# An attention phase whose engines each get their own order of a pair's steps

**Profiler page.** The page is one execution under the profiler, slowest core; times in us unless marked ns, Lnnn a source line. Parts: engine busy times, 40 slices in busy tenths (PEclk is TensorE's granted clock), DMA queues, the critical chain, the costliest instruction groups (busy, mean ns, idle before and its releaser), DMA issues. The chain is left out here.

```text
span 743.1 us, 16221 instructions
## 1 busy us (share of the span) xinstructions
PE 576.2 (78%) x6417; PEld 408.1 (55%) x6417; DVE 474.8 (64%) x1278; ACT 356.0 (48%) x705; POOL 278.1 (37%) x277
## 2 busy tenths in 40 slices
PE   1477876878768764699999997768788889748998
PEld 1457765666656653377677774233343344424886
DVE  3437476575754643755888878788788898512443
ACT  1365454655546431576666653112244444543554
POOL 3536255362553312024666555214244443430000
PEclk9777999999999995699999998588899999966998
DMA  6400000000000001000000000000000000000112
GB/s 211 167 1 1 1 2 1 2 2 1 2 1 1 2 1 43 0 1 1 1 1 2 1 1 0 2 1 3 2 3 3 2 3 3 1 0 1 67 77 86
DMA packets 2811, 13.03 MB, mean 18 GB/s; under 512 B 304, under 2 KB 560, under 8 KB 2352
## 3 DMA queue, kind: packets, MB, share of 16 engines
q1 hardware_dynamic: 2736, 11.99, 4.3%
HBM read 7.80 MB, written 4.19 MB: 16 GB/s over the span
## 5 line engine op out<-in xcount | busy, mean ns | idle before, releaser
L880 PEld LDWEIGHTS banks<-pack,f_mid 128*128 128x128 f32 x512 | 66.6, 192 | 26.8 <-issue 25.8
L870 PE MATMUL banks<-f_hnT,pack 128*128 128x512 f32 x128 | 67.4, 611 | 2.5 <-ACT f_hnT L1101 2.5
L880 PE MATMUL banks<-pack,f_mid 128*128 128x128 f32 x512 | 68.0, 276 | 0.0
L928 PE MATMUL banks<-f_pT,select 128*128 128x512 bf16 x128 | 48.0, 431 | 20.1 <-DVE f_mid L1435 12.9
L1435 DVE TENSOR_TENSOR f_mid<-banks,XA 128x512 f32<-128x512 f32 x86 | 55.2, 683 | 12.7 <-PE banks L928 12.2
L1081 ACT ACTIVATE f_mid<-banks,pack 128x512 f32<-128x512 f32 x64 | 43.8, 685 | 32.6 <-PE banks L870 30.2
L1654 DVE TENSOR_TENSOR H<-XA,Y 128x128 f32<-128x128 f32 x64 | 23.8, 372 | 37.2 <-ACT Y L1621 37.2
L1621 ACT ACTIVATE Y<-banks,r_bias 128x64 f32<-128x64 f32 x128 | 33.3, 310 | 26.5 <-PE banks L1604 26.5
L248 PE MATMUL banks<-pack,a_xm 128*128 128x128 f32 x256 | 36.9, 307 | 7.2 <-ACT a_xm L413 7.2
L429 ACT ACTIVATE a_hn<-a_h,a_nsh,a_nr 128x128 f32<-128x128 f32 x32 | 13.2, 482 | 58.9 <-DVE a_nsh L659 58.9
L945 PE MATMUL banks<-f_mid,pack 32*32 32x256 f32 x1376 | 35.1, 425 | 7.2 <-DVE f_mid L1435 6.5
(11 more groups left out here) (239 smaller groups left out, 1416.2 us busy)
## 6 DMA issues: line engine op xcount, KB each, us to landing
out<-H SPq DMA_DIRECT2D x7, 512.0 KB, 2.6
XA<-in_x SPq DMA_DIRECT2D x1, 2048.0 KB, 7.1
pack<-in_pack SPq DMA_DIRECT2D x1, 1483.0 KB, 5.8
XA<-in_x SPq DMA_DIRECT2D x2, 512.0 KB, 5.3
XA<-in_x SPq DMA_DIRECT2D x1, 1024.0 KB, 4.7
pack<-in_pack SPq DMA_DIRECT2D x1, 626.0 KB, 4.8
pack<-in_pack SPq DMA_DIRECT2D x1, 579.0 KB, 3.6
f_select<-in_select SPq DMA_DIRECT2D x1, 512.0 KB, 3.6
```

The source lines that it names most:

```text
L870: pe.matmul(bank(1 + g % 3), w["w1"][:, k * P:k * P + P], half(hnT, q % 2), start=True, stop=True)\
L880: mm = pe.matmul(bank(4 + q % 2)[:, t * D:t * D + D], mid[:, at:at + P], w["w2"][:, k * D:k * D + D], start=(k == 0 and t == 0), stop=(k = ...
L928: pe.matmul(bank(4 + l), select[:, e * P:e * P + P], pT[:, p * N2 + l * W:p * N2 + l * W + W], start=True, stop=True).then_inc(s[f"spread{ ...
```

**Starting point.**

| | before |
|---|---|
| median of 3 runs | 746.85 us (745.97 to 747.52) |
| profiled execution | 744.89 us |
| its span | 743.1 us |
| busy in the span: TensorE (PE) / VectorE (DVE) / ScalarE (ACT) / GpSimd (POOL) | 78% / 64% / 48% / 37% |
| mean granted TensorE clock | 0.896 |
| 100 to 160 us of the span, busy of 60 us: PE / DVE / ACT / POOL | 44.85 / 39.18 / 33.41 / 28.87 us |

**Reference program.**

```python
def _L0_conv_ref(x, ...):                                   # B, CIN, D, NH, HD, MLP = 512, 32, 128, 8, 16, 512
    h = lax.conv_general_dilated(x, pe_w, (2, 2), 'VALID', ...) + pe_b
    h = _ln(h.reshape(Bn, D, 16).transpose(0, 2, 1), pe_g, pe_beta)
    hn = _ln(h, n1_g, n1_b)
    q = (hn @ wq)                                           # 8 heads of 16
    x_ = _ln(conv 2x2, stride 2, of hn with sr_w + sr_b, sr_g, sr_beta)   # 4 key tokens
    k, v = split(x_ @ wkv)
    attn = softmax(q @ k.T * HD ** -0.5)
    h = h + ((attn @ v) @ wp + bp)
    hn2 = _ln(h, n2_g, n2_b)
    h = h + gelu(hn2 @ w1 + b1) @ w2 + b2
x = x + _L0_conv_ref(_ln_c(x), ...)
x = ... mixture of experts; blur convolution; batch-normalised recurrence of 64 steps, unchanged by the diff
```

**Patch.** Each engine's loop gets its own order of steps and its own offset of pairs. Every wait that the old order had implied is written out.

```diff
-        def stages(i):
-            return [p if 0 <= p < PAIR else None for p in (i + 1, i, i - 1, i - 2)]
+        def on(p, step, *more):
+            if 0 <= p < PAIR:
+                step(p, *more)
...
# waits written out, TensorE
+                    if p: pe.wait_ge(s["xm_kept"], 4 * p)                    # turn_x
+                        pe.wait_ge(s["hnT_kept"], 2 * p + l + 1)             # query
+                    elif p: pe.wait_ge(s["p_kept"], p)                       # spread_values, u == 1
+                    pe.wait_ge(s["q_kept"], 2 * p + 2)                       # score
-                    if f is not None: pe.wait_ge(s["xm_kept"], 4 * (f + 1))  # average
+                    pe.wait_ge(s["v_lo_spread"], 2 * p + 2)                  # average
+                    pe.wait_ge(s["xm_kept"], 4 * min(p + 3, PAIR))           # average
# ScalarE, GpSimd, VectorE
+                            act.wait_ge(s["sr_done"], 2 * p)                 # keep_hn
+                        act.wait_ge(s["v_lo_done"], 2 * p)                   # keep_keys_and_values
+                    power: h waits for h_gained, sr for sr_normed, n for n_moved, n_normed, n_normed_d of pair p - 1
+                        dve.wait_ge(s["x_rstd"], 3 * p)                      # variance_x
+                    dve.wait_ge(s["n_rstd"], p + 1)                          # norm_n
...
# TensorE, range(-1, PAIR + 2) -> range(0, PAIR + 2); f = i, b = i - 1, c = i - 2
-  turn_x(f) score(c) turn_hn(b) embed(f) reduce_rows(b) turn_p(c) query(b) average(c) turn_sr(b) turn_a(c)
-  keys_and_values(b) spread_values(b, 0) project(c) spread_values(b, 1)
+  spread_values(i-2, 1) turn_x(i) spread_values(i-2, 0) score(i-2) embed(i) turn_hn(i-1) turn_p(i-2)
+  reduce_rows(i-1) average(i-2) query(i-1) turn_a(i-2) turn_sr(i-1) keys_and_values(i-1) project(i-2)
# ScalarE, range(-1, PAIR + 2) -> range(-2, PAIR + 2)
-  keep_x(f) keep_hn(b) exponent(c) square_x(e) square_h(f) keep_q(b) keep_p(c) keep_a(c) keep_sr(b)
-  keep_keys_and_values(b) keep_aT(c) guess_x(e) spread_keys(b) norm_n(f)
+  exponent(i-2) norm_n(i-1) square_h(i) keep_hn(i-1) keep_p(i-2) guess_x(i+1) keep_a(i-2) keep_q(i-1)
+  keep_sr(i-1) keep_aT(i-2) keep_keys_and_values(i-1) spread_keys(i-1) keep_x(i+1) square_x(i+2)
# GpSimd, range(-1, PAIR + 2)
-  center_x(e) add_bias(b) power_sr(b) power_h(f) add_beta(f) scale_x(e) spread_keys(b) power_n(f)
+  add_beta(i-1) scale_x(i) spread_keys(i-2) power_n(i-1) center_x(i+1) add_bias(i-2) power_h(i) power_sr(i-1)
# VectorE, range(-1, PAIR + 2) -> range(-2, PAIR + 2)
-  shift_n(b) norm_n(b) sum_x(e) shift_scores(c) weigh_keys(c) variance_x(e) stats_sr(b) variance_h(f)
-  norm_sr(b) rstd_x(e) gain_h(f) mask_values(b, 0) stats_n(f) add_residual(c) mask_values(b, 1)
+  weigh_keys(i-2) variance_h(i) variance_x(i+1) stats_sr(i-1) gain_h(i) norm_sr(i-1) rstd_x(i+1) stats_n(i)
+  add_residual(i-2) mask_values(i-1, 1) sum_x(i+2) mask_values(i-1, 0) shift_scores(i-1) shift_n(i) norm_n(i)
```

More of the change, by code:

```diff
@@ L227, in turn_x @@
                     pe.wait_ge(s["x_normed"], 2 * p + 2)
+                    if p:
+                        pe.wait_ge(s["xm_kept"], 4 * p)
                     if p >= 2:
@@ L300, in spread_values @@
                         pe.wait_ge(s["q_kept"], 2 * p + 2)
+                    elif p:
+                        pe.wait_ge(s["p_kept"], p)
                     for l in range(2):
@@ L324, in turn_p, with average @@
                     mm.then_inc(s["p_turned"], 1)
-                def average(p, f):
+                def average(p):
+                    pe.wait_ge(s["v_lo_spread"], 2 * p + 2)
                     pe.wait_ge(s["p_kept"], p + 1)
-                    if f is not None:
-                        pe.wait_ge(s["xm_kept"], 4 * (f + 1))
+                    pe.wait_ge(s["xm_kept"], 4 * min(p + 3, PAIR))
                     for l in range(2):
@@ L360, in _ @@
                 mm.then_inc(s["pe_summed"], 1)
[L361 to L389, removed]
+                for i in range(0, PAIR + 2):
+                    on(i - 2, spread_values, 1)
+                    on(i, turn_x)
+                    on(i - 2, spread_values, 0)
+                    on(i - 2, score)
+                    on(i, embed)
+                    on(i - 1, turn_hn)
+                    on(i - 2, turn_p)
+                    on(i - 1, reduce_rows)
+                    on(i - 2, average)
+                    on(i - 1, query)
+                    on(i - 2, turn_a)
+                    on(i - 1, turn_sr)
+                    on(i - 1, keys_and_values)
+                    on(i - 2, project)
             @block.scalar
@@ L494, in _ @@
                 load_table(act, "exp")
[L495 to L523, removed]
+                for i in range(-2, PAIR + 2):
+                    on(i - 2, exponent)
+                    on(i - 1, norm_n)
+                    on(i, square_h)
+                    on(i - 1, keep_hn)
+                    on(i - 2, keep_p)
+                    on(i + 1, guess_x)
+                    on(i - 2, keep_a)
+                    on(i - 1, keep_q)
+                    on(i - 1, keep_sr)
+                    on(i - 2, keep_aT)
+                    on(i - 1, keep_keys_and_values)
+                    on(i - 1, spread_keys)
+                    on(i + 1, keep_x)
+                    on(i + 2, square_x)
             @block.gpsimd
@@ L539, in scale_x, with power @@
                                            ALU.mult).then_inc(s["x_normed"], 1)
-                def power(name, y, v, p):
+                def power(p, name, y, v):
                     pool.wait_ge(s[name + "_var"], p + 1)
+                    if p:
+                        if name == "h":
+                            pool.wait_ge(s["h_gained"], 2 * p)
+                        if name == "sr":
+                            pool.wait_ge(s["sr_normed"], 2 * p)
+                        if name == "n":
+                            pool.wait_ge(s["n_moved"], p)
+                            pool.wait_ge(s["n_normed"], p)
+                            pool.wait_ge(s["n_normed_d"], p)
                     pool.tensor_tensor(y[:, :], v[:, :], half_p[:, 0:v.shape[-1]], ALU.pow).then_inc(s[name + "_rstd"], 1)
@@ L571, in _ @@
                 for i in range(-1, PAIR + 2):
[L572 to L586, removed]
+                    on(i - 1, add_beta)
+                    on(i, scale_x)
+                    on(i - 2, spread_keys)
+                    on(i - 1, power, "n", nr, nv)
+                    on(i + 1, center_x)
+                    on(i - 2, add_bias)
+                    on(i, power, "h", hr, hv)
+                    on(i - 1, power, "sr", sr, sv)
             @block.vector
@@ L600, in variance_x @@
                     dve.wait_ge(s["x_sqsummed"], p + 1)
+                    if p:
+                        dve.wait_ge(s["x_rstd"], 3 * p)
                     dve.tensor_scalar(xnv[:, :], xs2[:, :], -0.5 / C, -0.5e-6, ALU.mult, ALU.add).then_inc(s["x_nv"], 1)
@@ L744, in set_embedding @@
                                              op0=ALU.mult, op1=ALU.add).then_inc(s["pe_set"], 1)
[L746 to L757, removed]
+                for i in range(-2, PAIR + 2):
+                    on(i - 2, weigh_keys)
+                    on(i, variance_h)
+                    on(i + 1, variance_x)
+                    on(i - 1, stats_sr)
+                    on(i, gain_h)
+                    on(i - 1, norm_sr)
+                    on(i + 1, rstd_x)
                     if i == -1:
                         set_embedding()
[L760 to L777, removed]
+                    on(i, stats_n)
+                    on(i - 2, add_residual)
+                    on(i - 1, mask_values, 1)
+                    on(i + 2, sum_x)
+                    on(i - 1, mask_values, 0)
+                    on(i - 1, shift_scores)
+                    on(i, shift_n)
+                    on(i, norm_n)
 CHOOSE = 11
```

**Outcome.** New time over old: 0.9317, so faster.

The kernel with the new orders takes 695.56 us (693.52 to 697.58, 4 runs) against 746.41 us for the kernel before in the same comparison: a ratio of 0.9317, 95% interval 0.9286 to 0.9348. That is 50.9 us less. 719 us had been forecast, with a range down to 704.

The account below looks back on a forecast made before the run. No engine was taken as full: waits between engines held attention rounds at 30.5 us, over TensorE's 23 us floor. Six rounds saving 27 us, plus 2 less 1 for filling and draining, gave 746.9 - 28 = 719 us, range 704 to 736 (8 in 10).

Parts of the forecast that it names:

- the sign: Whole kernel: faster by over 0.2% at 0.91, within 0.2% at 0.02, slower by over 0.2% at 0.07.
- 28 us: Whole kernel: the forecast saving, 27 us from about six full rounds plus filling and draining, taken from 746.9 us.
- One engine's late step holds the others: Attention: VectorE's 6.49 us wait for ScalarE's guess of the root delays TensorE's next pair; the new order removes it.
- The spreading of values, 3.8 us, fills the 3.93 us hole: Attention, TensorE: 3.8 us of spreading moves in front of and behind the transposes of x, into their 3.93 us wait.
- A round of 26 us over a floor of 23 us: Attention rounds: 26 us in the new order against 30.5 before; TensorE's own pieces fill about 23 us.
- five stretches of TensorE: One attention round followed with measured durations: stretches of 7.5, 5, 5, 4 and 4.5 us, together 26 us.
- Six full rounds that save 4.5 us each: Attention part: about six full rounds, each 4.5 us shorter than 30.5 us, save 27 us.
- filling and draining: Start and end of the attention part: save perhaps 2 us more, less 1 us for a new wait at the start.
- The feared other side: Attention, ScalarE: copies of x hold back the exponent; round 31.5 us, kernel about 753 us; slower by over 0.2%: 0.07.

**Why the prediction was wrong, and what made the kernel faster.**

The main cause of the 50.9 us is that TensorE no longer waits for steps that the other engines ran too late or with nothing beside them: its waits fell from 7.55 to 1.83 us in a steady round, and the round from 30.51 to 23.27 us, with the same instructions. The prediction had the sign and the first of the causes right, but its 28 us were little more than half of the gain, below the range that it gave.

**One engine's late step holds the others: right.** The prediction named VectorE's 6.49 us wait for the guess of the root, which stood behind larger copies in ScalarE's in-order stream, as what delays TensorE's next pair. With that one step moved and all else in the old order, the kernel took 728.6 us against 745.6 and a round 27.20 us against 30.51; with it put back in the new order, 704.15 us against 695.56 and 24.88 us against 23.27. So it is worth 3.3 us a round alone and 1.6 us on top of the rest; the shares do not add.

**The spreading of values, 3.8 us, fills the 3.93 us hole: wrong as a mechanism.** The prediction had it move to in front of and behind the transposes of x. The high half stood right in front of them, ahead of the hole, in the old order too; only the low half, 1.95 us, moved, and it moved behind them, where it cannot fill a hole that lies ahead. With the low half put back to its old place the new kernel had no hole ahead of the transposes of x, for VectorE was already in time. It still took 713.0 us, 2.3 us more a round. What the move gives is that the transposes, and with them ScalarE's 4.6 us of copies of x, start earlier while TensorE has the low values to do: with the low half put back ScalarE stood 3.67 us for the transposes instead of 0.97, and TensorE waited 1.1 us for the copies of x and 0.7 us for the copy of keys and values.

**A round of 26 us over a floor of 23 us: both too long, and this is the step that failed.** The 26 us were five stretches of TensorE: values, transposes of x and scores; the shift of the scores and the normalisation; transposed rows, their copy and the reduction; statistics and normalisation of the reduced rows; their transpose, keys and values, and projection. Their starts in the timeline after, and the start of the next round:

```profile
103.26 1.95 PE L310 MATMUL banks<-a_kvT,pack 128*128 128x128 f32 x16
105.05 1.04 PE L238 MATMUL banks<-pack,a_xc 128*128 128x128 f32 x8
...
107.80 1.10 PE L324 MATMUL banks<-a_kblk,a_qT 128*32 128x64 f32 x64
108.83 3.84 PE L252 MATMUL banks<-pack,a_xm 128*128 128x128 f32 x32
113.84 1.09 PE L266 MATMUL banks<-pack,a_hn 128*128 128x128 f32 x8 [1.17 <-ACT a_hn L423]
...
118.69 1.16 PE L344 MATMUL banks<-a_vblk,a_pT 64*32 64x128 f32 x64
...
122.64 0.44 PE L290 MATMUL banks<-pack,a_srn 128*128 128x128 f32 x2
...
126.53 1.95 PE L310 MATMUL banks<-a_kvT,pack 128*128 128x128 f32 x16
```

The stretches took 5.57, 5.01, 4.85, 3.95 and 3.89 us, where 7.5, 5, 5, 4 and 4.5 had been put. Only the first and the last are off, the first by 1.9 and the last by 0.6 us. The first had transposes and scores at 1.94 and 1.78 us, taken from rows in which the granted clock was at its lower level of 1.2 GHz behind the hole. In the kernel after, where TensorE has no wait over 1.2 us in a steady round, they took 1.04 and 1.10 us at 2.4 GHz. That is 1.6 of the 1.9 us. The rest, and the 0.6 us of the last stretch, is largely overlap: in the last stretch the durations of the rows and the wait between them add up to 4.40 us, but matmul rows that follow each other without a wait start before the one ahead has ended, and from the first start to the next round's it is 3.89 us. The floor of 23 us was the busy time of rounds at a mean granted clock of 0.94; at 1.00 it is 21.3 us.

**In the steady rounds of the old order a higher clock alone gains nothing.** TensorE's busy time fell by 1.65 us a round, which looks like a gain of the clock. With 3.6 us of matmuls whose results nobody reads put into the hole of the old order, the granted clock rose to 1.00 and the kernel took 746.6 us against 746.2, each steady round 30.51 us as before. There the slowed matmuls ended in a wait for ScalarE's copies of x, which stood behind a wait for VectorE and took up what the matmuls lost. Where they stand in the chain they do cost: with two steps moved in the old order, ScalarE's guess and VectorE's masking of the low values, rounds of 26.55 and 28.19 us alternated, and in the longer one the stretch from the transposes of the averages to the values took 4.29 us instead of 2.65, the whole difference. What the new order would take at the lower clock was not measured. The Trainium skill, page "TensorE: Matmul & The Clock Gate", section "What's actually happening", has the array at 1.2 GHz after idling and at 2.4 GHz when busy. The transposes of x agree with that, 1.94 us behind the 3.93 us hole and 1.06 us with the hole filled; what it costs the kernel depends on the wait that follows.

**Six full rounds that save 4.5 us each: right in number, too small.** The four steady rounds saved 7.2 us each. The first full round, 35.77 us long at a mean granted clock of 0.85, was priced like the others and saved 12.5 us. With the two steps moved in the old order it took 27.14 us at a clock of 1.00, so 8.6 of the 12.5 us come with VectorE being in time and the clock being up; how they divide is open, for with matmuls put into the hole and no wait shortened it already took 32.22 us, from a start 2.0 us later. The sixth full round lies in what the table of the result calls the drain. Starts of the scores, before and then after, show it:

```profile
221.15 1.93 PE L316 MATMUL banks<-a_kblk,a_qT 128*32 128x64 f32 x64
248.51 1.10 PE L316 MATMUL banks<-a_kblk,a_qT 128*32 128x64 f32 x64 [2.13 <-DVE a_vblk L691]
```

```profile
177.61 1.10 PE L324 MATMUL banks<-a_kblk,a_qT 128*32 128x64 f32 x64
199.10 1.10 PE L324 MATMUL banks<-a_kblk,a_qT 128*32 128x64 f32 x64
204.22 1.34 PE L266 MATMUL banks<-pack,a_hn 128*128 128x128 f32 x8 [4.03 <-ACT a_hn L423]
```

It fell from 27.36 to 21.49 us. Counted from scores to scores, the six full rounds saved 46.4 us where 27 had been put, and filling and draining saved 1.9 us where 1 had been put, which was about right. In draining alone the new order loses 1.2 us; there TensorE stands 4.03 us for the normalised rows.

**The feared other side did not come.** It was that ScalarE's 4.5 us of copies of x would hold up exponent and normalisation, for a round of 31.5 us and a kernel of 753 us (26 us and 4.5 make 30.5; no row gave the other 1 us). In the kernel after, the exponent began 0.45 us after ScalarE fell idle, waiting for VectorE's shifted scores; the copies were already over.

The Trainium skill, page "Perfetto Trace Analysis", section "Optimization Strategy", says that consistent bubbles can mean too little SBUF or PSUM. The old hole fits that at first sight: the same 3.93 us in every round, TensorE waiting until the residual add had read two PSUM banks. But no bank was added, and the order alone took the bubble away.

Not isolated is what the earlier copies of x, the exponent ahead of them and the later scores give by themselves: the 3.3 us of the guess and the 2.3 us of the low values' spreading leave about 1.6 of the 7.24 us for these and for what the moves do together.

**What to carry to other kernels.**

When engines with in-order streams pass a pair of tiles around, look for a small step that stands behind larger ones and has a waiting consumer: moving a step of 0.5 us gave 17 us here. Closing the largest wait only shows the next one, so go on until each copy has another pair's matmuls beside it. Take a floor from rows at the full granted clock, measure a stretch from start to start and not as a sum of durations, and before counting a higher clock as a gain, ask which wait would take it up.

**What the runs showed of the hardware.**

- With 3.6 us of matmuls added in the hole the granted clock rose from 0.94 to 1.00 and the steady rounds stayed at 30.51 us (the kernel 746.6 against 746.2 us); a low clock in a profile is no proof of lost time.
- In the old order with ScalarE's guess and VectorE's masking of the low values moved, the transposes of the averages took 1.09 us in one round and 1.91 us in the next, behind the same waits of 1.18 and 0.76 us: with 5.2 us of short waits in a round the granted clock fell in every second round only.
- 8 added matmuls of 128x512 in f32 took 7.03 us and 4 took 3.60, 0.88 to 0.90 us each. The groups written "x4" for the queries (1.88 us) are two matmuls in the code, each recorded twice, and reading them as four had led to 3.8 us for the eight.
